# Splitting the second expert weights during the first attention, with shorter rings in the stage behind it

## The edit

The second expert weights get their high part's memory before the first attention, and all sixteen weight tiles are split there by GpSimd, four after each of the first four groups of heads. The routing stage loses its GpSimd program. To make room, the attention's plain buffers (raw inputs, probabilities, values, outputs) become views of one buffer, which in the first attention is the memory of the residual rows `z`, not yet written then. The joined stage keeps rings of 6 tiles instead of 8, and of 3 instead of 4 for its inner buffers; its two stores are issued 7 and 9 steps behind the load instead of 9 and 12.

```diff
-def attention(nc, tag, qkv, ao, causal, exp_scale, ident_d, aug_d=None, masks_d=None, ahead=None):
+def attention(nc, tag, qkv, ao, causal, exp_scale, ident_d, aug_d=None, masks_d=None, ahead=None, room=None):
...
+        if room is None: room=sb("room",[128,NT,DIM])
+        flat=room[:].rearrange("p t d -> p (t d)")
+        pr=flat[:,0:4096].rearrange("p (n h c) -> p n h c",n=4,h=2); raw=flat[:,4096:5632].rearrange("p (m t c) -> p m t c",m=3,t=TILES)
+        vn=flat[:,5632:6656].rearrange("p (s t h w) -> p s t h w",s=2,t=TILES,h=2); aon=flat[:,6656:7168].rearrange("p (t h d) -> p t h d",t=TILES,h=4); ot=flat[:,7168:7680]
...
-                    for k in range(KC): sp.dma_start(w1[:,k,:].bitcast(F32),w1_d[128*k:128*k+128,:]).then_inc(w_loaded[k],16)
-                    sp.dma_start(w2[:].bitcast(F32),w2_d.rearrange("(k p) n -> p k n",p=128)).then_inc(held_loaded,16)
+                    for k in range(KC): sp.dma_start(first[0][:,k,:].bitcast(F32),first[2][128*k:128*k+128,:]).then_inc(w_loaded[k],16)
+                    for k in range(2): sp.dma_start(second[0][:,2*k:2*k+2,:].bitcast(F32),second[2][256*k:256*k+256,:].rearrange("(k p) n -> p k n",p=128)).then_inc(w_loaded[2+k],16)
...
                 def split(i):
-                    at=slice(1024*i,1024*i+1024)
-                    pool.wait_ge(w_loaded[i*KC//PARTS],16)
-                    nc.gpsimd.tensor_copy(high_flat[:,at],raw_flat[:,at].bitcast(F32)).then_inc(high_ready,1)
+                    raw,high=split_tiles[i]
+                    pool.wait_ge(w_loaded[i//4],16)
+                    nc.gpsimd.tensor_copy(high,raw.bitcast(F32)).then_inc(high_ready,1)
                     pool.wait_ge(high_ready,1).then_inc(high_ready,-1)
-                    nc.gpsimd.tensor_tensor(raw_flat[:,at],raw_flat[:,at].bitcast(F32),high_flat[:,at].bitcast(F32),ALU.subtract).then_inc(low_done,1)
+                    nc.gpsimd.tensor_tensor(raw,raw.bitcast(F32),high.bitcast(F32),ALU.subtract).then_inc(low_done,1)
                 group(0,first=True)
-                if ahead:
-                    for i in range(PARTS//2): split(i)
+                for turn in range(4 if ahead else 0):
+                    if turn: group(0)
+                    for i in range(4*turn,4*turn+4): split(i)
...
-                    with pool.Fori(1,BATCH*GROUPS):
+                    with pool.Fori(4 if ahead else 1,BATCH*GROUPS):
                         group(0)
                 values(1)
                 if ahead:
-                    for i in range(PARTS//2,PARTS): split(i)
...
-        RL=8; at=m.sb("at",[128,RL,DIM]); xt=m.sb("xt",[128,RL,DIM]); aT=m.sb("aT",[128,2,DIM])
-        RY=3; RT=4; s1=m.sb("s1",[128,RT,STAT]); s2=m.sb("s2",[128,RL,STAT]); t_=m.sb("t",[128,RT,DIM])
+        RL=8 if last else 6; at=m.sb("at",[128,RL,DIM]); xt=m.sb("xt",[128,RL,DIM]); aT=m.sb("aT",[128,2,DIM])
+        RY=3; RT=4 if last else 3; s1=m.sb("s1",[128,RT,STAT]); s2=m.sb("s2",[128,RL,STAT]); t_=m.sb("t",[128,RT,DIM])
...
-                for n in range(NT+12):
-                    new,x,k=tiles(n,0,9,12)
+                KEEP=12 if last else 9
+                for n in range(NT+KEEP):
+                    new,x,k=tiles(n,0,7,KEEP)
...
-            if prepare:
-                raw,high=(v[:].rearrange("p k n -> p (k n)") for v in prepare)
-                high_ready=m.sem("high_ready"); low_done=m.sem("low_done")
-                @block.gpsimd
-                def _(pool):
-                    for i in range(8):
-                        at=slice(1024*i,1024*i+1024)
-                        nc.gpsimd.tensor_copy(high[:,at],raw[:,at].bitcast(F32)).then_inc(high_ready,1)
-                        pool.wait_ge(high_ready,1).then_inc(high_ready,-1)
-                        nc.gpsimd.tensor_tensor(raw[:,at],raw[:,at].bitcast(F32),high[:,at].bitcast(F32),ALU.subtract).then_inc(low_done,1)
-                    pool.wait_ge(low_done,8)
...
-            attention(nc,"att0",qkv,ao,False,1.0/DIM**0.5,ident,ahead=(w1,w1_0,w1h,w2,w2_0,held,held_d))
+            attention(nc,"att0",qkv,ao,False,1.0/DIM**0.5,ident,ahead=((w1,w1h,w1_0),(w2,w2h,w2_0),held,held_d),room=z)
...
-                route(nc,f"route{loop}",logits,held,weight,tile_expert,source,target,prepare=(w2,w2h) if loop==0 else None)
+                route(nc,f"route{loop}",logits,held,weight,tile_expert,source,target)
```

More of the change, by code:

```diff
@@ L41, in attention @@
         ident=sb("ident",[128,128])
-        raw=sb("raw",[128,3,TILES,64])
         qn=sb("qn",[128,2,TILES,2,WIDE],F32R); kn=sb("kn",[128,2,TILES,2,WIDE],F32R); identr=sb("identr",[128,128],F32R)
         hiR=sb("hiR",[128,2,TILES,2,HD],F32R)
-        vn=sb("vn",[128,2,TILES,2,32])
         qT=sb("qT",[128,2,SEQ],F32R)
         kT=sb("kT",[128,2,SEQ],F32R)
-        pr=sb("pr",[128,4,2,512])
-        ot=sb("ot",[128,512])
         mparts=sb("mparts",[128,2,2,2*TILES]); m16=sb("m16",[128,2*TILES]); mT=sb("mT",[2*TILES,128],F32R)
-        osum=sb("osum",[128,4,2,HD+1]); rcp=sb("rcp",[128,4,2,1]); aon=sb("aon",[128,TILES,4,HD])
+        osum=sb("osum",[128,4,2,HD+1]); rcp=sb("rcp",[128,4,2,1]);
+        if room is None: room=sb("room",[128,NT,DIM])
+        flat=room[:].rearrange("p t d -> p (t d)")
+        pr=flat[:,0:4096].rearrange("p (n h c) -> p n h c",n=4,h=2); raw=flat[:,4096:5632].rearrange("p (m t c) -> p m t c",m=3,t=TILES)
+        vn=flat[:,5632:6656].rearrange("p (s t h w) -> p s t h w",s=2,t=TILES,h=2); aon=flat[:,6656:7168].rearrange("p (t h d) -> p t h d",t=TILES,h=4); ot=flat[:,7168:7680]
         if causal:
@@ L56, in attention @@
         if ahead:
[L58 to L61, removed]
+            first,second,held,held_d=ahead
+            w_loaded=[sem(f"w_loaded{i}") for i in range(4)]; high_ready=sem("high_ready"); low_done=sem("low_done"); held_loaded=sem("held_loaded")
+            PARTS=16
+            split_tiles=[(raw[:].rearrange("p k n -> p (k n)")[:,1024*i:1024*i+1024],high[:].rearrange("p k n -> p (k n)")[:,1024*i:1024*i+1024]) for raw,high,_ in (first,second) for i in range(8)]
         S=ps("S",[128,3,2,512]); OP=ps("OP",[128,512]); TP=ps("TP",[128,512])
@@ L207, in _ @@
                 if ahead:
-                    for i in range(PARTS//2,PARTS): split(i)
                     pool.wait_ge(low_done,PARTS)
-                    pool.wait_ge(held_loaded,16*(1+len(held)))
+                    pool.wait_ge(held_loaded,16*len(held))
             @block.tensor
@@ L1071, in _, with route @@
                         if u==TILES-1: mm.then_inc(l_full,1)
-def route(nc,tag,lg,held,weight,eid,source,target,prepare=None):
+def route(nc,tag,lg,held,weight,eid,source,target):
     with Mem(nc,tag) as m:
@@ L1763, in two_layers @@
         with Mem(nc,"ffn0") as f:
-            w1,w1h=(f.sb(n,[128,KC,EXPERTS*F0],F32R) for n in ("w1","w1h")); w2=f.sb("w2",[128,F0//128,EXPERTS*DIM],F32R)
+            w1,w1h=(f.sb(n,[128,KC,EXPERTS*F0],F32R) for n in ("w1","w1h")); w2,w2h=(f.sb(n,[128,F0//128,EXPERTS*DIM],F32R) for n in ("w2","w2h"))
             held=(f.sb("ident",[128,128]),f.sb("wg",[128,KC,LG]),f.sb("nw",[128,DIM]),f.sb("trif",[128,2,128]),f.sb("key",[128,GR,NT]),
@@ L1771, in two_layers @@
             post_gate(nc,"post0",ao,w_out0,x,ident,x_out=x1,z=z,gate=(logits,scaled,held))
-            w2h=f.sb("w2h",[128,F0//128,EXPERTS*DIM],F32R)
             for loop in range(2):
                 if loop==1: rms_logits(nc,"rms1",z,rstd,logits,scaled,held,(weight,mixed))
-                route(nc,f"route{loop}",logits,held,weight,tile_expert,source,target,prepare=(w2,w2h) if loop==0 else None)
+                route(nc,f"route{loop}",logits,held,weight,tile_expert,source,target)
                 experts(nc,f"experts{loop}",scaled,source,target,tile_expert,w1,w2,w1h,w2h,mixed,held)
```

## The computation

```
x = x + layernorm(attention0(layernorm(x)))
z = layernorm(x)
for loop in range(2):                       # same weights in both loops
    xn = rmsnorm(z, norm_w)
    combine = top_2_of_4_groups(xn) * top_1_of_2_experts(xn)
    h = silu(xn @ w1[e])                    # 8 experts, 256 -> 512
    y = h @ w2[e]                           # 512 -> 256
    z = z + sum over the chosen experts of combine * y
x = x + layernorm(z)
x = x + layernorm(attention1(layernorm(x)))   # causal, with position slopes
x = x + layernorm(balanced_experts(layernorm(x)))
```

## Baseline

| what | value |
|---|---|
| time, median of 3 (lowest to highest) | 3332.83 us (3326.93 to 3336.69) |
| time of the profiled execution | 3330.74 us |
| its span in the trace | 3329.0 us |
| PE (TensorE) busy | 2685.7 us, 81% |
| DVE (VectorE) busy | 1965.9 us, 59% |
| ACT (ScalarE) busy | 1609.3 us, 48% |
| POOL (GpSimd) busy | 968.8 us, 29% |
| granted TensorE clock, mean | 0.904 |

### One profiled run, no edit

One profiled execution on the slowest core, in us unless ns is written; L12 is line 12 of the kernel. 1 busy time (PEld: TensorE's weight loads), 2 busy tenths in 40 slices (PEclk: granted clock), 3 DMA queues, 4 the chain that ended last, 5 costly groups with the idle time before them and its releaser, 6 DMA issues. The chain is left out here.

```text
span 3329.0 us, 62821 instructions
## 1 busy us (share of the span) xinstructions
PE 2685.7 (81%) x16332; PEld 1589.0 (48%) x16333; DVE 1965.9 (59%) x4549; ACT 1609.3 (48%) x2512; POOL 968.8 (29%) x1660
## 2 busy tenths in 40 slices
PE   8699999999987289964899596888888878628877
PEld 5333333333335278844688443444444435415554
DVE  3478888788757733346433363667776745456640
ACT  3277777777777234333333253566666653302112
POOL 1411111111116345520355364222222204303333
PEclk9699999999999589975899898999999996659999
DMA  6500010101006012232122284111111104322231
GB/s 166 177 20 19 19 24 14 26 13 26 19 4 196 15 56 67 67 106 72 46 70 68 75 226 128 24 26 26 26 26 26 26 24 137 115 74 83 92 100 62
DMA packets 365545, 215.06 MB, mean 65 GB/s; under 512 B 284766, under 2 KB 345698, under 8 KB 364647
## 3 DMA queue, kind: packets, MB, share of 16 engines
q1 hardware_dynamic: 235688, 110.84, 12.4%
q10 hardware_dynamic: 111808, 50.34, 5.3%
q0 software_dynamic: 17920, 52.46, 5.0%
HBM read 129.13 MB, written 85.98 MB: 65 GB/s over the span
## 5 line engine op out<-in xcount | busy, mean ns | idle before, releaser
L339 ACT ACTIVATE att_pr<-att_S 128x1024 f32<-128x1024 f32 (+1 forms) x896 | 835.9, 941 | 426.1 <-ACTq L346 423.2
L379 DVE TENSOR_REDUCE att_mparts<-att_S 128x2 f32<-128x1024 f32 x640 | 776.9, 1225 | 168.8 <-DVEq L375 165.1
L255 PE MATMUL att_S<-att_qT,att_kT 64*128 64x512 f32 (+3 forms) x1792 | 429.8, 472 | 45.3 <-PEq L250 44.1
L271 PE MATMUL att_OP<-att_pr,att_vn 128*32 128x512 f32 (+3 forms) x3584 | 450.8, 564 | 1.0 <-PEq L265 0.7
L243 PE MATMUL att_S<-att_kT,att_qT 64*128 64x512 f32 (+3 forms) x1792 | 390.3, 430 | 75.7 <-PEq L237 65.9
L255 PEld LDWEIGHTS att_S<-att_qT,att_kT 64*128 64x128 f32 x1792 | 174.7, 184 | 470.0 <-issue 458.8
L179 POOL COPY att_vn<-att_raw 128x256 f32<-128x256 f32 x64 | 25.4, 398 | 1147.9 <-POOLq L178 1147.9
L243 PEld LDWEIGHTS att_S<-att_kT,att_qT 64*128 64x128 f32 x1792 | 187.8, 190 | 174.5 <-issue 168.6
L385 DVE CUSTOM_DVE_ANT_0 att_unused<-att_S,att_mask 128x128 f32<-128x128 f32 (+3 forms) x512 | 228.3, 488 | 69.6 <-DVEq L375 69.6
L1257 POOL DMA_INDIRECT experts_xs<-scaled,ffn_source x144 | 140.5, 975 | 316.9 <-PEq L1288 143.8
L1354 DVE COPY experts_y<-experts_Y 128x256 f32<-128x256 f32 x144 | 61.1, 424 | 220.7 <-DVEq L1353 220.7
(11 more groups left out here) (317 smaller groups left out, 4907.2 us busy)
## 6 DMA issues: line engine op xcount, KB each, us to landing
qkv<-qkv_y ACTq DMA_DIRECT2D x64, 384.0 KB, 3.3
att_raw<-qkv SPq DMA_DIRECT2D x96, 256.0 KB, 3.3
rows<-post_rows ACTq DMA_DIRECT2D x32, 384.0 KB, 2.8
ffn_w<-in_w ACTq DMA_DIRECT2D x12, 1024.0 KB
ao<-att_aon SPq DMA_DIRECT2D x32, 256.0 KB, 2.9
post_at<-ao SPq DMA_DIRECT2D x64, 128.0 KB, 3.1
rms_rows<-mixed SPq DMA_DIRECT2D x32, 256.0 KB, 3.6
qkv_rows<-mixed SPq DMA_DIRECT2D x32, 256.0 KB, 2.9
```

The costliest lines, as they stand in the source:

```text
L255: mm=pe.matmul(S[:,b,h,f:512],kT[r,s,kt*128:kt*128+128],qT[r,s,c*512+f:c*512+512],start=True,stop=not diag)
L271: mm=pe.matmul(OP[32*j:32*j+32,f:512],vn[:,s,kt,h,:],pr[:,n%4,h,f:512],start=kt<2,stop=g in last_groups,skip_group_check=True)
L339: nc.scalar.activation(pr[:,n%4,:,f:512],S[:,ring["e",n],:,f:512],ACT.Exp,scale=exp_scale).then_inc(s_free[ring["e",n]],1)
L379: nc.vector.tensor_reduce(mparts[:,s,:,2*qt+half],S[:,b,:,0:width(qt,half)],AX.X,ALU.max).then_inc(end,1)
```

## A guess before measuring

The prediction took the first routing stage to be bound by VectorE's serial chain of small operations. It summed -16.6 (routing) + 1 (attention) + 1 (short rings) = -14.6 us, or 3318 us, range 3309 to 3327.

## Timing with the edit

About level: a run takes 0.43% less time than it did.

The changed kernel takes 3316.30 us (median of 6 runs, 3313.34 to 3319.49) against 3331.05 us for the kernel before (6 runs, 3326.16 to 3336.69): 14.75 us less, a ratio of 0.9957 with a 95% interval of 0.9944 to 0.997. The profiled execution of the changed kernel took 3319.49 us, the longest of its six, so the two traces differ by less than the medians (11.4 us of span).

The account below looks back on a forecast made before the run.

Parts of the forecast that it names:

- the stage's gain: First routing stage: without the split it falls from 80.9 us to the second routing's 64.3 us, 16.6 us, all on the path.
- VectorE is held up while GpSimd subtracts: First routing stage: one multiply with the same operands takes 2374 ns in the slow case and 291 ns in the fast one.
- the eight halves: First routing stage: GpSimd's weight split, said to run from 1095 us to about 1123 us, about as long as the chain's early part.
- 1 us forecast for a few held-up operations: First attention: a few small SBUF operations of VectorE may be held up by the moved splits, charged at 1 us.
- the row maxima, which read PSUM, would not notice: First attention: VectorE's row maxima hardly notice the splits, 1216 ns beside them and 1223 ns just after.
- 1 us forecast for the short rings: Joined stage: with rings of 6 the spare time falls to about one tile, giving a few short waits, 1 us in all.
- The loads do start later, as forecast: Joined stage: with rings of 6 loads start about two tiles later than with 8; a load lands in 2.8 us, 3.9 at most.
- The way to a slower kernel that the prediction named: Joined stage: load landings enter the loop, 0.9 us on each of 32 tiles, 29 us, giving 3345 us; chance of slower 0.05.
- 2.5 us a tile: Joined stage: it was said to turn a tile in roughly 2.5 us.

## Looking back

### Why the prediction was right

**The main cause: VectorE no longer stands behind GpSimd in the first routing stage.** The prediction took the stage's gain from a comparison inside the trace of before: the same chain of small VectorE operations took 80.9 us in the first loop, with the split of the second expert weights beside it, and 64.3 us in the second loop, without. With the change the first loop's routing takes 64.3 us. With everything changed but the split put back into this stage, the routing took 80.5 us and the kernel 3332.23 us, against 3332.34 us before and 3316.30 us changed. So that one move is worth 16.2 us in the stage and 15.9 us in the time. Without it nothing is left of the gain that can be told from the scatter (ratio to before 1.0004, interval 0.9994 to 1.0013), although the attention's buffers lay in their new place and the rings were short in that kernel too.

**How the split held VectorE up.** The prediction said that VectorE is held up while GpSimd subtracts. (The split is of eight tiles, each with a cast and a subtraction, and not of the eight halves that it speaks of.) That step was too narrow: casts do the same, each for as long as it lasts. The forecast did not suffer from it, because its size came from the comparison of the two loops and not from the subtractions. With 24 casts of 1.04 us in place of 8 casts and 8 subtractions, GpSimd was busy for 25.0 us instead of 26.9 and the first routing still took 77.5 us in one run; a multiply begun under a cast ended 0.14 us behind that cast. With 24 memsets instead, GpSimd busy for 22.8 us, the multiplies took their plain 0.29 us and the routing 66.5 us, also in one run. A VectorE operation with two SBUF inputs therefore waits for the end of the SBUF-reading GpSimd instruction that it meets, and while GpSimd issues one instruction behind the other, VectorE gets through about one such operation for each of them (16 beside the 16 instructions of the split, counting a cast and an operation with a constant, which were held up in the same way; 22 beside the 24 casts). Reductions, with one input, were not held up. The two timelines of the kernel before show the step once, VectorE:

```profile
1106.29 0.37 DVE L1133 TENSOR_TENSOR route_e<-route_p,route_v 128x128 f32<-128x128 f32 x1
1106.81 2.37 DVE L1133 TENSOR_TENSOR route_e<-route_e,ffn_key 128x128 f32<-128x128 f32 x1
1109.33 0.38 DVE L1135 TENSOR_REDUCE route_a<-route_e 128x32 f32<-128x128 f32 x1
1109.86 0.37 DVE L1133 TENSOR_TENSOR route_oh<-route_e,route_a 128x128 f32<-128x128 f32 x1
```

GpSimd:

```profile
1105.41 1.11 POOL L1102 CAST ffn_w2h<-ffn_w 128x1024 fp32r<-128x1024 f32 x1
1106.70 2.34 POOL L1104 TENSOR_TENSOR ffn_w<-ffn_w,ffn_w2h 128x1024 fp32r<-128x1024 f32 x1 [0.18 <-POOLq L1103]
1108.98 1.10 POOL L1102 CAST ffn_w2h<-ffn_w 128x1024 fp32r<-128x1024 f32 x1
```

Each two-input operation ends 0.13 to 0.15 us behind a GpSimd instruction (1106.66 behind 1106.52, 1109.18 behind 1109.04, 1110.23 behind 1110.08). The Trainium skill's page "SBUF — State Buffer", section "Who interferes with whom", says that a VectorE instruction with two SBUF inputs contends with a GpSimd instruction that reads SBUF and not with one that only writes it, that the port pair they share is an exclusive lock, and that the order of issue decides who blocks. The runs agree: 2374 ns under a subtraction, 1059 ns under a cast, 291 ns under memsets, and a subtraction that came second had to wait in its turn (2.44 us instead of 2.37, below).

**The attention: 1 us forecast for a few held-up operations.** The prediction charged 1 us for small SBUF operations of VectorE beside the splits. It was one operation, and it cost 1.7 us. The splits that follow the second group of heads meet the scaling of an attention output, VectorE's only operation with two SBUF inputs in that stretch. VectorE in the changed kernel, by time:

```profile
193.24 2.22 DVE L400 TENSOR_TENSOR l_z<-att_osum,att_rcp 128x128 f32<-128x128 f32 x1
195.72 3.49 DVE L380 TENSOR_REDUCE att_mparts<-att_S 128x2 f32<-128x1024 f32 x3 [0.26 <-DVEq L376]
```

GpSimd beside it:

```profile
192.94 2.37 POOL L196 TENSOR_TENSOR ffn_w<-ffn_w,ffn_w1h 128x1024 fp32r<-128x1024 f32 x1 [0.18 <-POOLq L195]
```

and VectorE at the same place in the kernel before:

```profile
191.70 0.28 DVE L399 TENSOR_TENSOR att_aon<-att_osum,att_rcp 128x128 f32<-128x128 f32 x1
192.24 3.68 DVE L379 TENSOR_REDUCE att_mparts<-att_S 128x2 f32<-128x1024 f32 x3 [0.26 <-DVEq L375]
```

The scaling takes 2.22 us instead of 0.28, and the row maxima behind it, which free TensorE's score banks, start later. From this scaling to the next is 208.33 - 193.24 = 15.09 us in the changed kernel and 205.06 - 191.70 = 13.36 us before: 1.73 us. The kernel with the second weights' split put back into the routing shows the same 2.22 us and 15.08 us, since these four tiles are those of the first weights that lay behind the last group before. The tiles of the second weights, after the third and fourth group, meet a scaling too, but there the scaling comes first. It begins in the 0.18 us between a cast and the next subtraction and runs its plain 0.28 us, and GpSimd's subtraction takes 2.44 us instead of 2.37. After the third group, VectorE:

```profile
247.56 0.28 DVE L400 TENSOR_TENSOR l_z<-att_osum,att_rcp 128x128 f32<-128x128 f32 x1
```

GpSimd:

```profile
246.42 1.03 POOL L194 CAST ffn_w2h<-ffn_w 128x1024 fp32r<-128x1024 f32 x1
247.63 2.44 POOL L196 TENSOR_TENSOR ffn_w<-ffn_w,ffn_w2h 128x1024 fp32r<-128x1024 f32 x1 [0.18 <-POOLq L195]
```

From this scaling to the next is 261.55 - 247.56 = 13.99 us, as in the kernel before (258.26 - 244.27 = 13.99), and behind the fourth group the step is 13.80 against 13.81 us. So a few tenths of a microsecond decided between 1.7 us and nothing. The prediction had no term for that, and that its 1 us lies near is in part luck. The forecast that the row maxima, which read PSUM, would not notice held: they take 1.22 to 1.23 us each with these splits and without.

The rest of the attention's 3.0 us does not come from the tiles that the change adds. From GpSimd's first memset to the first scaling the changed kernel takes 70.7 us against 68.8 us before, 2.0 us more, and behind the held-up step its remaining steps take 0.7 us less. In that early stretch the granted clock of TensorE (last but two in these windows, 0.5 being 1.2 GHz) rose later in this execution. Changed kernel:

```profile
160.00:164.00 4.00, 3.55 (x16) 1.35 (x16) 1.77 (x3) 1.94 (x2) 1.18 (x3) 0.50 0.00 0
```

Kernel before:

```profile
160.00:164.00 4.00, 3.16 (x24) 0.86 (x16) 2.50 (x3) 1.94 (x2) 1.56 (x4) 0.91 0.00 0
```

The kernel with the split put back runs the same program up to there and shows 0.89, with 69.4 us to the first scaling, so the late rise is not the change's. In the six traces the clock rises 47.0 to 57.3 us behind that memset and the first scaling follows in the same order, after 67.9 to 70.7 us. The four kernels that have the attention of before spread from 67.9 to 69.4 us there by themselves.

**The joined stage: 1 us forecast for the short rings.** Traces with rings of 6 show 93.2, 92.6 and 91.7 us, those with rings of 8 show 91.2, 92.5 and 91.1 us; the means differ by 0.9 us and the sets overlap. The kernel before with the short rings alone took 3332.14 us, a ratio of 1.0006 (0.9996 to 1.0015). The clock accounts for part of the overlap. Over the first 70 us of the stage its mean was 0.92 or 0.93 in four of the traces: with rings of 8 these took 91.2 and 91.1 us, with rings of 6 92.6 and 91.7 us. In the other two, where it fell to half in between for longest, it was 0.87 with rings of 8 (92.5 us) and 0.88 with rings of 6 (93.2 us, the changed kernel). At a like clock the short rings thus cost 0.7 to 1.0 us, by one execution each, near the 1 us forecast. The loads do start later, as forecast (the last one 70.9 us behind the first instead of 65.5 us), and still land in 2.6 us in the median. The way to a slower kernel that the prediction named, 0.9 us lost on each of 32 tiles, did not come. It showed no row for that price, nor for its 2.5 us a tile: behind the first filling of the ring the loads follow each other every 2.2 us before and every 2.3 us with the change.

**The sum.** -16.6 us in the routing, +1.7 us for the held-up scaling and +0.9 us for the rings make -14.0 us; the medians say -14.75 us. The forecast terms were -16.6, +1 and +1, so the term of the attention was put 0.7 us too low, which the measurement of the time (95% interval of the ratio 0.9944 to 0.997, or 10 to 19 us) cannot see. That the forecast of -14.6 us and the measured -14.75 us agree so closely is luck: the median of the kernel before alone was 3332.83 us in three runs, 3331.05 in six and 3332.34 in nineteen.

### What to carry to other kernels

When a stage runs twice in a trace, once with a helper beside it and once without, the difference of the two is a good first price of the helper: here it said 16.6 us, and putting the helper back cost 16.2 us in the stage. Whether work on GpSimd is free depends on what VectorE does on its path meanwhile. Beside reductions of PSUM, with one two-input SBUF operation every 13 us or so, 16 tiles of split weights cost 1.7 us; beside a chain of small SBUF operations 8 tiles cost 16.6 us. A raised mean duration of a small operation at unchanged shape (2374 ns against 291 ns) is the mark of such a wait, since the profile counts the standing as busy time.

### What was not expected of the hardware

- Casts hold VectorE up nearly as subtractions do: subtractions and casts in turn, 26.9 us of GpSimd time, cost 16.6 us; casts alone, 25.0 us, cost 77.5 - 64.3 = 13.2 us. That is 0.62 and 0.53 us for each microsecond of GpSimd time.
- Memsets, which read nothing, left all two-input operations at their plain times (0.29 us for 128 x 128) but held up casts and operations with one SBUF input and one or two constants: 0.95 us instead of 0.23 us for one of 128 x 128. The Trainium skill's page "SBUF — State Buffer", section "Who interferes with whom", counts these among the operations that can take VectorE's second port pair; the runs agree.
- In the attention, a single operation held up for 1.94 us moved everything behind it by 1.73 us, although TensorE was the busier engine of the stage (740 us against 639 us of VectorE, from 180 to 1000 us in the kernel before).
- The granted clock of the joined stage fell to 0.50 for a few microseconds in some executions (1025 to 1029 us in the changed kernel, 1021 to 1025 us in the one with 24 casts in place of the split) and not in others, with either size of rings. The traces with the two longest dips are the slowest of their ring size in this stage: 93.2 us beside 92.6 and 91.7, and 92.5 us beside 91.2 and 91.1.
